# GpSimd's additions of output tiles, five slots later in its program

**Profile.** How to read it: one execution, slowest core, us unless ns; L and a number is a source line. 1 busy time by engine, 2 the same in 40 slices (tenths; PEclk the granted TensorE clock), 3 DMA queues, 4 the chain that set the end, 5 groups by cost and what they waited for, 6 DMA issues and landing times.

```text
span 2343.0 us, 36908 instructions; the slowest of 8 cores (2307.5 to 2343.0 us)
## 1 busy us (share of the span) xinstructions
PE 1692.0 (72%) x8410; PEld 721.5 (31%) x8410; DVE 1655.6 (71%) x1871; ACT 1245.8 (53%) x2074; POOL 1641.5 (70%) x1499
## 2 busy tenths in 40 slices
PE   4644487698769777888768667987897778555664
PEld 1211133343234332332323323433343333222322
DVE  2574389797979698868769688979797979660000
ACT  3543376456646664546546544776577656442232
POOL 2473478677868686758748677988888788865675
PEclk9766799899889888877789878988999989777897
DMA  8499964977597769887987736776877678636867
GB/s 217 132 130 185 144 180 141 180 130 170 138 202 121 173 176 193 182 166 142 200 183 128 148 108 146 214 159 159 206 200 167 147 189 220 153 61 123 141 111 127
DMA packets 186738, 374.50 MB, mean 160 GB/s; under 512 B 29006, under 2 KB 62926, under 8 KB 184480
## 3 DMA queue, kind: packets, MB, share of 16 engines
q1 hardware_dynamic: 125952, 255.55, 40.4%
q0 software_dynamic: 60576, 116.61, 33.1%
HBM read 435.69 MB, written 127.48 MB: 240 GB/s over the span
## 4 chain that ended last, share of the span: by engine, by line
DMA 27%; issue 18%; PE 16%; DVE 16%; POOL 10%; ACT 6%; SPq 3%; another core or an unknown queue 2%; DVEq 1%; POOLq 0%; ACTq 0%
DVE h L1096 9%; PE pG L1566 7%; POOL dbu L1406 6%; DMA ring<-wsb 6%; DMA out<-xtok,xf 5%; DMA out<-ost 5%; PE pG L1656 3%; PE pG L1695 2%; ACT pA L925 2%; DMA ost<-wst 2%; DMA hrow<-wst 2%; DMA w1s<-w2b,xf 2%; DMA dud<-du 2%; SPq L884 1%
## 5 line engine op out<-in xcount | busy, mean ns | idle before, releaser
L1406 POOL TENSOR_TENSOR dbu<-rep,brep 128x512 bf16<-128x512 bf16 x984 | 1148.1, 1243 | 344.4 <-DVE h L1096 297.8
L1096 DVE TENSOR_TENSOR_SCAN h<-pA,state,dbu 128x512 bf16<-128x512 f32 x768 | 944.8, 1266 | 137.9 <-POOL dbu L1406 106.0
L925 ACT ACTIVATE pA<-rep,acol 128x512 f32<-128x512 bf16 x1024 | 701.9, 689 | 600.2 <-DVE h L1096 559.7
L1566 PE MATMUL pG<-xnT,ring 128*128 128x512 bf16 x1536 | 410.6, 420 | 128.3 <-DMA ring<-wsb 102.2
L1695 PE MATMUL pG<-w1s,xn 128*128 128x512 bf16 x1136 | 304.9, 423 | 125.4 <-DMA w1s<-w2b,xf 66.7
L1096 DVE TENSOR_TENSOR_SCAN h<-pA,dbu 128x512 bf16<-128x512 f32 x256 | 303.0, 1209 | 98.0 <-ACT pA L925 74.9
L1566 PEld LDWEIGHTS pG<-xnT,ring 128*128 128x128 bf16 x1536 | 153.9, 105 | 343.2 <-issue 222.0
L1559 PE MATMUL pY<-h,csel 128*32 128x512 bf16 x1024 | 111.7, 425 | 193.6 <-DVE h L1096 191.6
L1695 PEld LDWEIGHTS pG<-w1s,xn 128*128 128x128 bf16 x1136 | 114.1, 106 | 288.3 <-issue 199.0
L936 ACT ACTIVATE tt<-pG 128x512 f32<-128x512 f32 x256 | 148.4, 582 | 65.3 <-PE pG L1566 37.7
L1056 ACT ACTIVATE xtok<-pG,xf 128x512 f32<-128x512 f32 x142 | 96.1, 679 | 142.2 <-PE pG L1695 104.5
(11 more groups left out here) (142 smaller groups left out, 1882.7 us busy)
## 6 DMA issues: line engine op xcount, KB each, us to landing
rep<-dud SPq DMA_DIRECT2D x256, 256.0 KB
ring<-wsb SPq DMA_DIRECT2D x230, 256.0 KB
brep<-bd SPq DMA_DIRECT2D x64, 512.0 KB
w2b<-w POOLq DMA_DIRECT2D x32, 512.0 KB
xtok<-x SPq DMA_DIRECT2D x30, 512.0 KB, 5.6
dud<-dlt SPq DMA_DIRECT2D x16, 512.0 KB, 3.2
dud<-du SPq DMA_DIRECT2D x64, 128.0 KB
out<-ost SPq DMA_DIRECT2D x32, 256.0 KB, 6.0
```

The costliest lines, as they stand in the source:

```text
L925: sc.activation(pA[:, k % R_DA, :], rep[:, rr % R_REP, 0, :], AF.Exp, scale=acol[:, col:col + 1]).then_inc(S.s_exp, 1)
L1096: v.tensor_tensor_scan(h[:, k % R_H, :], pA[:, k % R_DA, :], dbu[:, k % R_DB, :], 0.0 if c % 4 == 0 else state[:, si:si + 1], ALU.mult, AL ...
L1406: g.tensor_tensor(dbu[:, k % R_DB, :], rep[:, rr % R_REP, 1, :], brep[:, n % 2, ng, :], ALU.mult).then_inc(S.s_dbu, 1)
L1566: ins = t.matmul(bank, lhs[:, 128 * kc:128 * (kc + 1)], xnT[:, c % 2, :, kc, :], start=(kc == 0), stop=(kc == 7))
```

**Starting point.**

| what | value |
| --- | --- |
| median of three runs | 2356.48 us (2336.38 to 2398.61) |
| profiled execution | 2344.74 us, span 2343.0 us |
| VectorE busy | 1655.6 us (71%) |
| GpSimd busy | 1641.5 us (70%) |
| TensorE busy | 1692.0 us (72%) |
| ScalarE busy | 1245.8 us (53%) |
| scans | 768 with a state (944.8 us) and 256 without (303.0 us) |

**Reference program.**

```python
xn = _layernorm(x, axis=-1)
x = x + mamba(xn) + ffn(xn)          # x: 16 x 2048 x 1024
# mamba: the selective scan, gated
xp = x @ in_proj_w.T + in_proj_b;  u, v = jnp.split(xp, 2, axis=-1)
delta = jax.nn.softplus(u @ delta_proj_w.T);  A = -jnp.exp(a_log)
h = exp(delta * A) * h + delta * u_conv * B   # 16 states per channel, in time order
y = sum_n(h * c_param) * jax.nn.silu(v)
# ffn: a shared expert and the top 2 of 8 routed experts
shared_out = _swiglu(fx @ w_shared_in) @ w_shared_out
hid = _swiglu(fx @ w1_shared)
for e in range(E):
    routed_out = routed_out + wdense[:, e:e + 1] * (hid @ w2[e])
```

**Change tried.** An addition of an output tile of chunks 4 to 7 goes into GpSimd's list at slot a + 6, where a is the slot of ScalarE's copy into the buffer, and no longer at slot a + 1. The waits between the two kinds of additions are worked out from the new order.

```diff
         elif kind == "ou":
             free = on_act(a, ("ou",) + args)
             if c >= CADD:
-                on_pool(a + 1, ("add",) + args)
+                on_pool(a + 6, ("add",) + args)
             else:
```

**Predicted.** The prediction took the scan to set the pace, fed by GpSimd's products and ScalarE's exponentials. Its terms of +40, about -20 and +12 us summed to about +30 us, for a forecast of 2383 us, range 2340 to 2420.

**Outcome.** Slower: a run takes 1.9% more time than it did.

| | before | after |
| --- | --- | --- |
| median of four runs each | 2351.81 us (2336.38 to 2398.61) | 2405.05 us (2377.59 to 2420.99) |
| ratio, 95% interval | | 1.0189 [1.0124, 1.0253] |
| spans of the profiled run, eight cores | 2307.5 to 2343.0 us | 2375.3 to 2407.8 us |
| VectorE busy on the slowest core | 1655.6 us | 1655.2 us |

The change cost 1.9%, some 44 us (0.0189 x 2351.81), with the same work. The ratio compares fast runs alone, so it is not the quotient of the two medians.

What follows compares the result with a forecast made beforehand.

Steps and rivals of the forecast that it cites:

- this mechanism: Output stage with two buffers: third and fourth evictions of each group wait for late additions, stopping the scan; +40 us.
- The waits of ScalarE: Seven groups before the scan ends: 14 eviction waits, each stopping the scan about 4 us, 56 against 15.4 us: +40.
- the 6.5 us: Each third or fourth eviction's wait: an issue of about 1 us and a landing of 5 us or more.
- the 5 us of a quiet stretch: Landing of an addition that a third or fourth eviction waits for, taken as 5 us or more.
- The gain on GpSimd's side: GpSimd no longer waits for evictions (11.9 us) and the 15.43 us wait for x's copy shrinks: about -20 us.
- the prediction's case for a faster kernel: Later slot removes half of GpSimd's 75 us of waits at additions, ScalarE's waits overlap with the rest: 2325 us.
- The tail: In the tail, output and expert additions wait for each other's landing, 3.7 to 4 us each: +12 us.
- three more turns: In the tail, the new order interleaves output and expert additions more, by three turns: +12 us.

**Why the prediction was right in direction and somewhat short in size.**

**The main cause.** The kernel became 1.9% slower (ratio 1.0189 [1.0124, 1.0253]) because two buffers serve each group of four output tiles: ScalarE's copy of the third tile into a buffer (the third eviction) waits until the addition of the first tile has landed, and that addition now starts later than ScalarE comes to the eviction. The exponentials behind the eviction then come late and the scan stops. ScalarE's waits before the 28 evictions that precede the last scan rose from 35.9 to 134.6 us, and the scans from number 590, just before the first addition, to the last took 853.0 us in place of 806.0. With only the first two additions of each group late the kernel was 3.7% slower, with only the last two late it was as fast as before (0.9988 [0.9948, 1.0029]). With four buffers from chunk 6 on, and the additions as late, the three groups of chunks 6 and 7 took 205.7 us against 222.5 with two; the kernel before took 202.8. The prediction had named this mechanism, evictions that wait for late additions and stop the scan, and it holds.

**The waits of ScalarE, the term that was too small.** The prediction had 14 waits of 6.5 us, of the third and fourth evictions of seven groups, 91 us in all, and 40 us more idle time of the scan. Measured were 134.6 us (means of eight cores), and the scan's idle time for exponentials from scan 590 on from 10.1 to 100.6 us, so 90 us more. The shape was another: the third eviction waits 10.7 to 23.4 us in the seven groups, 112.7 us together, and the fourth 18.7 us together, less than the 27.4 us of before, since the second addition mostly lands meanwhile. The slots had been read nearly right: in the list the addition stood four to six slots ahead of the eviction that needs its buffer, where the prediction has three to five, and with the change it stands from one slot ahead to one behind. Two things were left out of the 6.5 us. GpSimd comes to the addition's slot later than ScalarE to the eviction's: of the 112.7 us, 65.8 us are from the addition's start to the eviction's start, and the other 47 us pass before GpSimd starts it. And the landing is not the 5 us of a quiet stretch: in the second group of chunk 4 it is 16.9 us from the addition's start to the eviction, 9.5 us before.

What the late addition ran into there is seen on core 2 of the kernel after, in its timeline:

```profile
1421.97 2.75 SPq L884 DMA_DIRECT2D rep<-dud  x3
...
1424.87 0.51 SPq L834 DMA_DIRECT2D brep<-bd  x1
...
1426.68 1.00 POOL L1483 DMA_DIRECT2D out<-ost  x1
...
1427.78 8.05 SPq L806 DMA_DIRECT2D ring<-wsb  x4
1429.67 1.34 POOL L1483 DMA_DIRECT2D out<-ost  x1
1445.14 0.60 ACT L1035 ACTIVATE ost<-pG 128x512 f32<-128x512 f32 x1 [21.06 <-DMA out<-ost]
...
1446.84 3.63 DVE L1096 TENSOR_TENSOR_SCAN h<-pA,state,dbu 128x512 bf16<-128x512 f32 x3 [20.02 <-ACT pA L925]
```

and in the busy times of its engines by stretch (us, PE, PEld, DVE, ACT, POOL, then PEclk, DMA share, GB/s):

```profile
1418.00:1426.00 8.00, 7.24 (x30) 3.71 (x30) 8.00 (x10) 4.04 (x7) 6.97 (x7) 0.59 0.30 56
1426.00:1434.00 8.00, 3.74 (x21) 2.04 (x19) 0.82 (x1) 0.00 (x0) 5.00 (x6) 1.00 1.03 89
1434.00:1442.00 8.00, 0.00 (x0) 0.00 (x0) 0.00 (x0) 0.00 (x0) 0.03 (x1) 0.55 0.96 142
```

Four weight pieces (256 KB each), whose places the last matmuls of the group set free, are loaded just as the addition starts, behind three loads of 256 KB and one of 512 KB issued in the 5 us before, and the mean busy share of the DMA engines is close to 1 up to 1442. From 1434 to 1442 next to nothing is computed. On core 2 before, the first addition of this group was ahead of that burst:

```profile
1409.71 0.97 POOL L1483 DMA_DIRECT2D out<-ost  x1 [0.62 <-DVE h L1096]
...
1417.27 0.58 ACT L1035 ACTIVATE ost<-pG 128x512 f32<-128x512 f32 x1
...
1420.47 2.32 SPq L806 DMA_DIRECT2D ring<-wsb  x4
1421.19 0.60 ACT L1035 ACTIVATE ost<-pG 128x512 f32<-128x512 f32 x1 [0.34 <-DMA out<-ost]
```

That the burst is what lengthens the landing is inferred from these lines and not shown: no run took it away.

**The gain on GpSimd's side.** The prediction set about 20 us against the loss, because GpSimd would wait less at additions. The scan's idle time for products fell by 57 us, from 97.8 to 40.6 us from scan 590 on, more than that. It is no gain of the later place: while ScalarE holds up the scan, GpSimd catches up. With the additions of the first two tiles alone late, GpSimd waited at additions twice as long as before (113.0 us against 55.8), and still the scan's idle time for products fell to 19 us, in a kernel that was 3.7% slower. Where the last two additions alone were late, GpSimd's wait at additions fell by 14.3 us, the scan's idle time for products stayed (96.3 us), and so did the time. That also answers the prediction's case for a faster kernel (2325 us), in which GpSimd's waits at additions are what holds back the products.

**The tail.** The prediction had 12 us there, for three more turns in which output additions and expert additions wait for each other's landing. The list has two more (eight in place of six), and the tail went only from 247.6 to 250.5 us. The step that failed here is that the new waits come on top: GpSimd's idle time in front of the additions at these turns was 23.5 us after and 26.2 us before (means of eight cores). The waits for landings among it rose to 23.0 us, from 12.7 us, or 16.8 us with those for which the profile shows no cause; but 8.8 us that GpSimd had stood there for evictions were gone. Whether either sets the length of the tail stays open. With four buffers the late place and the old one differ by as little, 251.3 and 248.6 us.

**The sum.** The scan's idle time grew by 90 - 57 us, with 1 us more for TensorE by 34 us (108.8 to 143.2); VectorE's idle time rose by 48.9 us in all (123.9 to 172.8), the other 14 us in front of other work than scans; from scan 590 to the last the time grew by 47.0 us, and in the tail by 3. The prediction had 40, -20 and 12 us, some 30 us together (it then forecast 2383 us, 27 us above the 2356.48 us it knew of), against a measured 44 us by the ratio. Each of the three terms was wrong in size, the first, 40 us where the scan idled 90 us more for exponentials, by more than half. That the total came so near is in part luck: the errors partly cancelled.

The Trainium skill has the symptom. In "Perfetto Trace Analysis", section "Optimization Strategy", it says that the same gap repeating on the engine that should be saturated can mean that there isn't enough SBUF or PSUM for the next tile (buffer count, tile sizes). The traces agree: one long wait in each group of four tiles, 10.7 to 23.4 us, and none for a landing in the three groups that had four buffers.

**What to carry to other kernels.**

A store that frees a buffer belongs in the chain of whoever fills the buffer next: with two buffers for a run of four tiles, the first two stores are urgent and the last two are not. So before a store is moved later to spare its issuing engine a wait, count the slots to the next writer of its buffer, and take the landing time from a stretch with the DMA load that the new place has. A wait that goes away on one feeder of the bottleneck is worth nothing when the other feeder then holds it up; only the time of the bottleneck engine between two of its own instructions tells.

**What the runs showed of the hardware.**

The same 256 KB addition into `out`, issued by GpSimd, landed 3.8 to 14.8 us after its start (median 4.9 us) on core 0 before, and 3.6 to 20.0 us (median 5.0 us) on core 4 after; the longest stand in chunk 4. The Trainium skill, "DMA: Bandwidth & Descriptors", section "Anatomy of one DMA — SWDGE (gpsimd) path", gives a fit of 2.0 us plus the bytes divided by 436e3 for a DMA on GpSimd's path, by which 262,144 bytes take an estimated 2.6 us; every landing measured here is longer, and the measurement decides. Neither 14.3 us less waiting on GpSimd (the additions of the last two tiles alone late) nor four buffers in place of two with the additions at the old place moved the time beyond the interval of the measurement (0.9988 [0.9948, 1.0029] and 0.9994 [0.9948, 1.0041]), although GpSimd is 70% busy and the scan waits most for its products.
